# Column attention: GpSimd sums two chunks, three uneven groups of value products, reciprocals on a strip moved by DMA

### What does this kernel compute?

```python
def _L0_xattn_ref(q, k, v):          # q: layernorm(x); k = v = ctx_2048
    b, d, m = q.shape                # 16, 256, 512
    h = N_HEAD                       # 8, so 32 rows a head
    qh = q.reshape(b * h, d // h, m)
    kh = k.reshape(b * h, d // h, -1)
    vh = v.reshape(b * h, c // h, -1)
    qk = jnp.einsum('bdm,bdn->bmn', qh, kh) * scale
    sm = jax.nn.softmax(qk, axis=-1)
    ret = jnp.einsum('bmn,bcn->bcm', sm, vh)
    return ret.reshape(b, c, m)

x = x + jnp.tanh(g_xattn[0]) * _L0_xattn_ref(_layernorm(x, axis=-1), ctx_2048, ctx_2048)
```

### What was edited?

GpSimd adds the first two chunks of `probs` of a tile, and the denominator takes one product with ones over that sum in place of two. The 16 pairs of a tile are cut 5, 5 and 6 in place of 4, 4, 4 and 4, with value products between: one numerator and one denominator; the denominator of the sums, two numerators and the transposes of ctx; one numerator and one denominator. `probs` has three buffers in place of two. The reciprocal is no longer taken on 128 x 512 values but on the 4 distinct rows: three DMAs on ScalarE's queue a tile take them to a 128 x 16 strip, store the strip's reciprocal to DRAM and spread it back over 128 partitions; the last two tiles keep the full reciprocal. The residual comes one tile later. The layernorm's small operations on VectorE are put one by one between maxima, and x is loaded in halves.

```diff
+def column_attention(nc, c, x_in, ctx_in, x_res, weights, raw, raw_loaded, recip_d):
...
     AHEAD = 2
+    CHUNKS = 3
+    DENS = 3
+    STRIP = D // ROWS
+    FIRST, SECOND = 4, 9
...
-        probs = sb("probs", [P, 2, HEADS, D])
+        probs = sb("probs", [P, CHUNKS, HEADS, D])
+        sums = sb("sums", [P, HEADS, D])
...
         PER_TILE = NT * HEADS + 1
 
         def v_item(t):
-            return 0 if t == 0 else PER_TILE * (t - 1) + 13
+            return 0 if t == 0 else PER_TILE * (t - 1) + SECOND + 2
 
         def item(t, k, h):
-            return 1 + PER_TILE * t + HEADS * k + h + (1 if k == 3 and t + 1 < TILES else 0)
+            i = HEADS * k + h
+            return 1 + PER_TILE * t + i + (1 if i > SECOND and t + 1 < TILES else 0)
...
-                if t % QUAD == 1 and t // QUAD + 3 < QUADS:
-                    load_x(t // QUAD + 3, 0, QUAD, x_loaded[t // QUAD + 3])
+                if t % 2 == 0:
+                    q, n = t // QUAD + 2, t % QUAD
+                    load_x(q, n, n + 2, x_loaded[min(q, QUADS - 1)][n // 2])
...
+            def add_chunks(t):
+                for h in every:
+                    pool.wait_ge(ring_read, item(t, 1, h) + 1)
+                    if h == 0:
+                        wait(pool, den_done, DENS * t)
+                    nc.gpsimd.tensor_tensor(sums[:, h, :], probs[:, NT * t % CHUNKS, h, :],
+                                            probs[:, (NT * t + 1) % CHUNKS, h, :], ALU.add).then_inc(summed, 1)
+
             def residual(t):
                 if t < 0:
                     return
-                pool.wait_ge(recip_done, 2 * t + 2)
-                wait(pool, x_added, t)
-                nc.gpsimd.tensor_tensor(scaled[:], even[:, t % 2, :], recip[:], ALU.mult).then_inc(scaled_done, 1)
+                pool.wait_ge(even_out, t + 1)
+                if t < BY_STRIP:
+                    pool.wait_ge(recip_landed, 16 * t + 16)
+                else:
+                    pool.wait_ge(recip_done, 2 * (t - BY_STRIP) + 2)
+                nc.gpsimd.tensor_tensor(even[:, t % 2, :], even[:, t % 2, :], recip[:], ALU.mult
+                                        ).then_inc(scaled_done, 1)
                 pool.wait_ge(scaled_done, t + 1)
-                nc.gpsimd.tensor_tensor(x_res[:, t, :], scaled[:], x_res[:, t, :], ALU.add).then_inc(x_added, 1)
...
             q_lo(2)
             for t in range(TILES):
+                add_chunks(t)
                 k_lo(t + 3)
-                residual(t - 1)
+                residual(t - 2)
                 q_lo(t + 3)
+            residual(TILES - 2)
...
             def exps(t, k, h):
                 n = item(t, k, h)
                 act.wait_ge(ring_filled, n + 1)
-                if h == 0:
-                    wait(act, pv_done, NT * t + k - 1)
-                nc.scalar.activation(probs[:, k % 2, h, :], ps_st[n % RING][:], ACT.Exp, scale=SCALE
+                old = NT * t + k - CHUNKS
+                if old >= 0:
+                    if h == 0:
+                        act.wait_ge(num_done, old + 1)
+                    if old % NT < 2:
+                        act.wait_ge(summed, HEADS * (old // NT) + h + 1)
+                    elif h == 0:
+                        act.wait_ge(den_done, DENS * (old // NT) + old % NT - 1)
+                nc.scalar.activation(probs[:, (NT * t + k) % CHUNKS, h, :], ps_st[n % RING][:], ACT.Exp, scale=SCALE
                                      ).then_inc(ring_read, 1)
 
-            def evacuate(t, dst, bank):
+            def evacuate_num(t):
                 if t < 0:
                     return
-                if bank == 0:
-                    act.wait_ge(pv_done, NT * t + NT)
-                    wait(act, scaled_done, t - 1)
-                nc.scalar.activation(dst[:, t % 2, :], ps_od[bank][:], ACT.Copy).then_inc(evacuated, 1)
+                act.wait_ge(num_done, NT * t + NT)
+                wait(act, x_added, t - 1)
+                nc.scalar.activation(even[:, t % 2, :], ps_od[0][:], ACT.Copy).then_inc(even_out, 1)
+
+            def evacuate_den(t):
+                if t < 0:
+                    return
+                act.wait_ge(den_done, DENS * t + DENS)
+                wait(act, strip_landed, 16 * min(t, BY_STRIP))
+                if t > BY_STRIP:
+                    act.wait_ge(recip_done, 2 * (t - BY_STRIP))
+                nc.scalar.activation(denominators[:], ps_od[1][:], ACT.Copy).then_inc(den_out, 1)
+
+            def take_strip(t):
+                if t < 0 or t >= BY_STRIP:
+                    return
+                act.wait_ge(den_out, t + 1)
+                wait(act, strip_done, t)
+                act.dma_start(strip[:], denominators[0:P:ROWS, :]).then_inc(strip_landed, 16)
+
+            def store_strip(t):
+                if t < 0 or t >= BY_STRIP:
+                    return
+                act.wait_ge(strip_done, t + 1)
+                wait(act, recip_landed, 16 * t)
+                act.dma_start(recip_d.rearrange("h (c j) -> (h c) j", j=STRIP), recip_strip[:]
+                              ).then_inc(recip_stored, 16)
+
+            def spread_recip(t):
+                if t < 0 or t >= BY_STRIP:
+                    return
+                act.wait_ge(recip_stored, 16 * t + 16)
+                wait(act, scaled_done, t)
+                act.dma_start(recip[:], bass.AP(tensor=recip_d.tensor, offset=0, ap=[[D, HEADS], [0, ROWS], [1, D]])
+                              ).then_inc(recip_landed, 16)
...
             norm(2)
             q_hi(2)
             for t in range(TILES):
-                for k in range(NT):
-                    if k == 1:
-                        evacuate(t - 1, even, 0)
-                        evacuate(t - 1, denominators, 1)
-                    exps(t, k, 0)
-                    exps(t, k, 1)
-                    if k == 2:
-                        norm(t + 3)
-                    if k == 3:
-                        q_hi(t + 3)
-                    exps(t, k, 2)
-                    exps(t, k, 3)
-                    if k == 1:
+                for i in range(NT * HEADS):
+                    exps(t, i // HEADS, i % HEADS)
+                    if i == FIRST:
+                        store_strip(t - 2)
+                        evacuate_num(t - 1)
+                    if i == SECOND:
                         k_hi(t + 3)
-                    if k == 2:
+                        spread_recip(t - 2)
+                        evacuate_den(t - 1)
                         v_copy(t + 1)
-            evacuate(TILES - 1, even, 0)
-            evacuate(TILES - 1, denominators, 1)
+                        take_strip(t - 1)
+                norm(t + 3)
+                q_hi(t + 3)
+            evacuate_den(TILES - 1)
+            evacuate_num(TILES - 1)
 
...
-            def reciprocals(t, half):
-                if t < 0:
-                    return
-                cols = slice(D // 2 * half, D // 2 * (half + 1))
-                if half == 0:
-                    dve.wait_ge(evacuated, 2 * t + 2)
-                    wait(dve, scaled_done, t)
-                nc.vector.reciprocal(recip[:, cols], denominators[:, t % 2, cols]).then_inc(recip_done, 1)
+            def chain_op(part, n):
+                if part > QUADS:
+                    return
+                q, cols, y, tmp, base = chain_of(part)
+                if n == 0:
...
+            def reciprocals(t):
+                dve.wait_ge(den_out, t + 1)
+                dve.wait_ge(scaled_done, t)
+                for half in range(2):
+                    cols = slice(D // 2 * half, D // 2 * (half + 1))
+                    nc.vector.reciprocal(recip[:, cols], denominators[:, cols]).then_inc(recip_done, 1)
+
+            def strip_reciprocal(t):
+                if t < 0 or t >= BY_STRIP:
+                    return
+                dve.wait_ge(strip_landed, 16 * t + 16)
+                wait(dve, recip_stored, 16 * t)
+                nc.vector.reciprocal(recip_strip[:], strip[:]).then_inc(strip_done, 1)
 
...
-                for k in range(NT):
-                    for n in range(NT):
-                        maximum(NT * (HEADS * (t + 1) + k) + AHEAD + n)
-                    if k == 0:
-                        statistics(t + 2 * QUAD - 1)
-                        if t % QUAD == 0:
-                            guess(part)
-                        if t % QUAD == 1:
-                            newton(part, 2)
-                            negated_mean(part)
-                    if k == 1:
-                        reciprocals(t - 1, 0)
-                    if k == 2:
-                        reciprocals(t - 1, 1)
-                    if k == 3 and t % QUAD == 0:
-                        newton(part, 0)
-                        newton(part, 1)
-            reciprocals(TILES - 1, 0)
-            reciprocals(TILES - 1, 1)
+                for i in range(NT * HEADS):
+                    maximum(NT * HEADS * (t + 1) + AHEAD + i)
+                    if i == FIRST:
```

(169 more changed lines are left out.)

### What does the profiler show before the change?

One profiled execution on the slowest core, in us unless ns is written; L12 is line 12 of the kernel. 1 busy time (PEld: TensorE's weight loads), 2 busy tenths in 40 slices (PEclk: granted clock), 3 DMA queues, 4 the chain that ended last, 5 costly groups with the idle time before them and its releaser, 6 DMA issues. The chain is left out here.

```text
span 1948.4 us, 28891 instructions
## 1 busy us (share of the span) xinstructions
PE 1803.9 (93%) x10088; PEld 1351.5 (69%) x10088; DVE 1368.3 (70%) x2579; ACT 739.4 (38%) x1406; POOL 531.4 (27%) x367
## 2 busy tenths in 40 slices
PE   4999999999978999999999625999999999999996
PEld 2555555555537898898988524888888878888885
DVE  6888889888756888888887555675555555555643
ACT  2666667667652222222222102333333323233321
POOL 4233332223220000000000003244444343535342
PEclk9999999999998999999999656999999999999998
DMA  6454555444501111101111122233334433334231
GB/s 179 125 132 114 127 133 128 118 114 115 145 9 44 44 48 50 65 32 65 45 52 66 45 85 82 92 113 103 114 103 134 122 101 120 119 98 125 92 105 25
DMA packets 116491, 181.59 MB, mean 93 GB/s; under 512 B 31128, under 2 KB 31128, under 8 KB 116384
## 3 DMA queue, kind: packets, MB, share of 16 engines
q1 hardware_dynamic: 99872, 145.04, 25.6%
q0 software_dynamic: 7808, 18.36, 4.5%
q10 hardware_dynamic: 8704, 16.78, 2.3%
HBM read 104.36 MB, written 25.17 MB: 66 GB/s over the span
## 5 line engine op out<-in xcount | busy, mean ns | idle before, releaser
L488 DVE TENSOR_REDUCE maxima<-ps_s 128x1 fp32r<-128x512 f32 x512 | 317.7, 684 | 76.1 <-PE ps_s L553 68.3
L1467 POOL TENSOR_TENSOR w_lo<-w_raw,w_hi 128x512 fp32r<-128x512 f32 x128 | 223.5, 1746 | 429.0 <-ACT w_hi L1460 417.2
L395 ACT ACTIVATE probs<-ps_st 128x512 f32<-128x512 f32 x512 | 272.1, 605 | 110.2 <-PE ps_st L561 110.2
L1675 DVE CAST hidden_hi<-hidden 128x512 fp32r<-128x512 f32 x128 | 56.8, 444 | 304.2 <-ACT hidden L1625 155.3
L1625 ACT ACTIVATE hidden<-ps_h 128x512 f32<-128x512 f32 x128 | 76.6, 599 | 462.2 <-PE ps_h L1748 462.2
L553 PE MATMUL ps_s<-k_stack,q_stack 96*128 96x512 f32 x512 | 237.2, 469 | 14.4 <-DMA q_stack<-q_nat 9.5
L553 PEld LDWEIGHTS ps_s<-k_stack,q_stack 96*128 96x128 f32 x512 | 158.2, 309 | 117.0 <-DVE maxima L488 61.4
L1474 DVE TENSOR_TENSOR w_lo<-w_raw,w_hi 128x512 fp32r<-128x512 f32 x128 | 217.1, 1697 | 0.0
L561 PE MATMUL ps_st<-q_stack,k_stack 97*128 97x512 f32 x512 | 205.2, 404 | 6.0 <-DMA q_stack<-maxima 4.4
L1748 PE MATMUL ps_h<-rows_t_hi,w_hi 128*128 128x512 f32 x512 | 206.0, 402 | 4.8 <-issue 3.4
L1748 PE MATMUL ps_h<-rows_t_lo,w_hi 128*128 128x512 f32 x512 | 203.8, 398 | 0.0
(11 more groups left out here) (235 smaller groups left out, 3447.9 us busy)
## 6 DMA issues: line engine op xcount, KB each, us to landing
w_raw<-in_L_ffn_W SPq DMA_DIRECT2D x64, 1024.0 KB, 7.4
k_stack<-k_nat SPq DMA_DIRECT2D x128, 128.0 KB, 2.6
q_stack<-q_nat SPq DMA_DIRECT2D x120, 128.0 KB, 2.6
ctx_nat<-in_ctx SPq DMA_DIRECT2D x32, 256.0 KB, 3.0
k_stack<-k_nat SPq DMA_DIRECT2D x128, 64.0 KB, 2.2
mem_raw<-in_ctx SPq DMA_DIRECT2D x16, 512.0 KB, 3.7
xhat_d<-xhat ACTq DMA_DIRECT2D x16, 512.0 KB, 3.6
out_x<-x_res ACTq DMA_DIRECT2D x16, 512.0 KB, 4.4
```

The costliest lines, as they stand in the source:

```text
L395: nc.scalar.activation(probs[:, k % 2, h, :], ps_st[n % RING][:], ACT.Exp, scale=SCALE).then_inc(ring_read, 1)
L488: nc.vector.tensor_reduce(maxima[:, h, j:j + 1], ps_s[n % RING][:], AX, ALU.max).then_inc(reduced, 1)
L1467: self.nc.gpsimd.tensor_tensor(self.w1[1][:, r], self.raw(t)[0], self.w1[0][:, r], ALU.subtract).then_inc(self.w1_lo_done, 1)
```

### How fast was the old version?

| | before |
|---|---|
| median of 3 runs | 1952.7 us (1950.58 to 1953.82) |
| the profiled execution: its time / its span | 1950.66 us / 1948.4 us |
| TensorE matmul busy, share of the span | 1803.9 us, 93% |
| VectorE busy | 1368.3 us, 70% |
| ScalarE busy | 739.4 us, 38% |
| GpSimd busy | 531.4 us, 27% |
| row maxima on VectorE, L488, one | 684 ns, x512 |
| exponentials on ScalarE, L395, one | 605 ns, x512 |
| value products, L571 (numerator) and L574 (denominator), one | 604 and 592 ns, x1024 each |
| reciprocal, L497, 128 x 256, one | 1742 ns, x64 |
| from 60 to 560 us: busy share of PE / DVE / ACT / POOL | about 100% / 87% / 69% / 31%, except the last 100 us |
| granted TensorE clock from 60 to 560 us | 1.00 of full speed |

### Faster or slower?

Change in run time: +1.0%.

The changed kernel took 1973.72 us (median of 4 runs, 1971.78 to 1973.9), against 1953.26 us before (median of 4 runs, 1950.58 to 1954.79). The ratio is 1.0104, 95% interval 1.0086 to 1.0121: about 20 us slower, where 30 us less were forecast.

What follows compares the result with a forecast made beforehand. The prediction took TensorE's order of work in the column attention, about 100% busy at full clock, as the bound. From 1952.7 us it took 41 us saved and added 11 us of costs: 1923 us, range 1906 to 1943.

Steps and rivals of the forecast that it cites:

- the overlap: ScalarE's queue: three more DMAs a tile counted only among small costs; no term for later landings on SyncE's queue.
- One of eight sets of value products and one of four switches leave the path: TensorE, column attention: 0.88 us and 0.39 us leave every tile, 1.27 us together, 41 us over 32 tiles.
- Costs of 0.3 to 0.4 us a tile: ScalarE's three DMA issues with waits, a burst's sixth pair, layernorm operations between maxima: estimated some 11 us in all.
- the forecast's tile of some 15.7 us: Column attention: tile time expected after the change, from about 16.6 us before.
- SyncE's queue comes close to being the limit: q's stacking lands about 12.4 us into a tile, next scores want it at about 12.5; reason to stay below full gain.
- The clock: TensorE, column attention: taken as about 100% busy at full clock, with no term for a drop.
- The way to a slower kernel: ScalarE waits for the strip's DMAs ahead of its exponentials; 2.5 us lost would end at 1990 us; slower 0.08.

### Why was the prediction wrong?

The main cause of the loss is one DMA that the forecast had priced by its issue and its own landing alone: the one that spreads the reciprocals of the softmax's denominators. It copies 4 rows of 2 KB from DRAM to 32 partitions each, with the 4 rows as the outermost dimension, and its 128 packets are dealt to 4 of the 16 DMA engines, where their starts span 3.8 us. The k, q and maxima that SyncE's queue stacks for the tiles ahead use all 16 engines, and their share on those four is late by 2 to 3 us; a semaphore that counts to 16 comes with the last. So the step that failed is the overlap: the new DMAs on ScalarE's queue were taken to leave the landings of SyncE's queue as they were. With this DMA cut into one for each head (32 rows outermost) and nothing else altered, the changed kernel took 1931.5 us in place of 1973.7 us. With such a DMA of four rows added to the old kernel it took 1987.4 us in place of 1952.4 us, and with sixteen rows of the same total size 1958.2 us.

The Trainium skill states the rule, on the page "DMA: Bandwidth & Descriptors", section "Why a DMA increments its semaphore by 16 and not by 1": on the path that ScalarE and SyncE issue on, the number of engines is the largest number up to 16 that divides the slowest dimension of both sides. By that rule the spread, 4 against 128, gets 4 engines, and 16 against 128 gets 16. The traces agree: the semaphore of the DMA with four rows shows four late steps and that of sixteen rows sixteen, and of 64 late DMAs of maxima (2 KB each, on SyncE's queue) in the changed kernel 55 had exactly four late steps; in the old kernel with sixteen rows none had. The Trainium skill's section "Queues, rings and completion order", on the same page, says that an increment lands only after all earlier writes of that engine, across its queues. The small rows of maxima, late although their own 2 KB are nothing, agree with it.

Point by point:

- *One of eight sets of value products and one of four switches leave the path, 1.27 us a tile.* The mechanism was right: with the spread cut by head, the tiles without small operations took 15.85 us against 16.60 us before, 0.75 us less, and by the starts the 0.5 us that is missing lies at the switches behind the longer bursts and ahead of the 15th and 16th pairs.
- *Costs of 0.3 to 0.4 us a tile for ScalarE's issues, the longer bursts and the layernorm's small operations between maxima.* This term was mis-sized. Those tiles show 0.5 us of it (1.27 less 0.75). Two of every four tiles, in which the small operations stand between maxima, took 17.0 and 17.1 us, which is 0.6 us more as a mean over four tiles. With the spread cut by head the mean of four tiles was 16.46 us against 16.74 us before, so the costs came to 1.0 us a tile in place of 0.3 to 0.4, and the forecast's tile of some 15.7 us was never reached. The first layer's second tile, though, began 8.5 us earlier than before, and what follows the 30th took 5 us less, which the forecast had no term for; that this kernel, at 1931.5 us, ends inside the forecast's range is in part luck.
- *SyncE's queue comes close to being the limit: q's last piece lands at 12.4 us in the tile, the next tile's scores want it at 12.5 us.* This step saw the place and failed in the number. It took the 2.6 us to landing of the kernel before as fixed (the row of the larger piece; the last piece is a smaller one, with 2.2 us), and held that three more DMAs on another queue do not touch it. In a tile looked at closely the last piece took some 5 us, and the scores wanted q at 12.7 us and got it at 13.8 us. The waits there sum to 40 us over the layer, against 1 us before.
- *The clock.* The forecast took full clock for granted; before, it was 1.00 from 46 to 579 us. After, it fell to half eleven times between 80 and 540 us, for 3.4 us each, and each fall began 0.03 to 1.74 us after such a wait had ended; with the spread cut by head it fell once in that stretch. Eleven times 3.4 us at half speed would be, as an estimate, 19 us of full speed; the starts show 11 us more than with the spread cut by head from the 16th pair to the next tile, where the falls are under way, beside 30 us more ahead of the 15th. Together they turn a tile of 16.6 us (mean of 28) into one of 17.9 us; it was 16.8 us before, so 32 us are lost over the layer. Its first tile started 5 us earlier and the rest of the program took 6 us less, so 21 us are left.
- *The way to a slower kernel: ScalarE stands at the waits for the strip's DMAs.* The direction was given, the mechanism was another. ScalarE waited for a landing of the strip once, 2.1 us, in the 500 us looked at. The chance of 0.08 was for the wrong path: the DMA did its harm on the engines it shares, not on the queue that issued it.

What stays open: no run took away the small operations or the longer bursts alone, so their shares are read from the trace; and what the falls of the clock cost by themselves is an estimate.

### What carries over to other kernels?

A DMA has a price for the others on its engines, not only its own bytes and issue time: here one such DMA a tile, whose result nothing used, cost the old kernel 35 us with its data on four engines and 6 us with the same bytes on sixteen. Ahead of adding one, look at its outermost dimension on both sides, above all a broadcast with few distinct rows in front, and at what lands just after it with little slack; a median time to landing does not show that a quarter of the engines is late (that of q's larger pieces stayed at 2.6 us here), the last step of a semaphore does. A queue whose slack has been worked out as 0.1 us is a limit, and should be priced as one.

### What did the runs show of the hardware that was not expected?

Operations of VectorE on only 128 x 4 elements took 0.6 to 0.85 us beside GpSimd and 0.14 us a moment later. This is the timeline of the changed kernel with the spread cut by head, first VectorE, then GpSimd.

```profile
439.85 0.71 DVE L570 TENSOR_SCALAR tmp<-tmp 128x4 int32<-128x4 int32 x1
440.48 0.68 DVE L554 TENSOR_REDUCE maxima<-ps_s 128x1 fp32r<-128x512 f32 x1
441.08 0.72 DVE L573 TENSOR_SCALAR rstd<-tmp 128x4 int32<-128x4 int32 x1
...
442.32 0.72 DVE L576 TENSOR_TENSOR tmp<-rstd 128x4 f32<-128x4 f32 x1
...
446.28 0.14 DVE L576 TENSOR_TENSOR tmp<-rstd 128x4 f32<-128x4 f32 x1
```

```profile
440.50 1.28 POOL L332 TENSOR_TENSOR k_nat<-ctx_nat,k_nat 128x512 fp32r<-128x512 f32 x1
441.73 1.29 POOL L358 TENSOR_TENSOR even<-even,recip 128x512 f32<-128x512 f32 x1
...
444.35 1.29 POOL L339 TENSOR_TENSOR q_nat<-xhat,q_nat 128x512 fp32r<-128x512 f32 x1
```

The small operations end at 440.56, 441.80 and 443.04 us, each within 0.03 us of the end of a GpSimd operation (440.54, 441.78, 443.02), and once GpSimd is idle, after 445.64 us, they take 0.14 us. A pair of maximum and small operation thus goes at GpSimd's pace of 1.24 us, while TensorE offers a pair every 0.47 us. The Trainium skill, on the page "SBUF — State Buffer", section "SBUF: two separate sides", calls the port pair that both engines use an exclusive lock, held for a whole instruction; these rows agree with it. In the kernel before, these operations had medians of 0.16 to 0.17 us. So, by these rows, more work on GpSimd made the layernorm's few small operations dear, and their new place between maxima put that on the path of TensorE, whose products started 1.14 us apart here (440.07 to 441.21) in place of 0.47. No run tested this alone.

The second thing is the clock: waits of 1 to 3 us in most tiles, on a TensorE that is over 90% busy in every 100 us, came with eleven falls to half speed between 80 and 540 us, each within 1.8 us after such a wait, where before there was none for 532 us.
